# Order of projections and taps in the convolution stages of a four-layer state-space network

## What was changed

Only the convolution stages are touched. Projection 1 moves behind taps 0 on TensorE and goes to banks 3 to 5 like the others, so each projection now waits for the copy of the one ahead of it. TensorE's taps wait for the copy of their own chunk and no longer for that of the next. VectorE waits for the copy of the next chunk ahead of its tap 6. The wait for the weights of `project_x` moves behind projection 1. The order behind projection 2 stays.

```diff
             def bank_of(c):
-                if not conv:
-                    return 3 * (c % 2)
-                return 0 if c == 1 else 3
+                return 3 if conv else 3 * (c % 2)
...
+                                if tap == TAPS - 3 and d == 0:
+                                    dve.wait_ge(pad_made, min(c + 2, NCH))
                                 if t == 0:
                                     dve.wait_ge(cv_mm, c * NDB + d + 1)
...
                     def project_in(c):
                         pe.wait_ge(xn_made, (c + 1) * NCB)
-                        wait(pe, pad_made, (c if c > 1 else 0) if conv else c - 1)
+                        wait(pe, pad_made, c if conv else c - 1)
...
                     def taps(c):
-                        pe.wait_ge(pad_made, min(c + 2, NCH))
+                        pe.wait_ge(pad_made, c + 1)
...
                     project_in(0)
-                    project_in(1)
-                    if not last:
+                    if not conv:
+                        project_in(1)
                         pe.wait_ge(xw_loaded, 16)
-                    if not conv:
                         for c in range(NCH):
...
                     pe.wait_ge(tap_made, PT * NDB)
                     pe.wait_ge(border, 4)
                     taps(0)
+                    project_in(1)
+                    if not last:
+                        pe.wait_ge(xw_loaded, 16)
                     project_in(2)
```

## What the kernel has to compute

```python
x = x + layer(_gn(x), ...)              # group norm, then the layer, four times

xz = jnp.einsum('bhwc,oc->bhwo', x, in_proj_w)       # 192 -> 2 * 384
xi, z = jnp.split(xz, 2, axis=-1)
xi = jax.lax.conv_general_dilated(xi, conv_w, window_strides=(1, 1), padding='SAME',
                                  feature_group_count=D_INNER, ...) + conv_b[None, :, None, None]
xi = jax.nn.silu(xi)
...
x_dbl = jnp.einsum('bkdl,kcd->bkcl', xs, x_proj_w)   # parameters of the scan
```

## The kernel as it stood

| quantity | value |
| --- | --- |
| time, median of 3 runs | 27776.43 us (27764.6 to 27779.45) |
| profiled execution, its own time | 27777.37 us |
| its span | 27775.6 us |
| mean granted TensorE clock | 0.983 |
| TensorE matmul busy | 26549.1 us (96%) |
| VectorE busy | 25760.6 us (93%) |
| GpSimd busy | 23393.2 us (84%) |
| ScalarE busy | 19518.1 us (70%) |
| L601 project_in, matmuls | x1536, 724.6 us |
| L480 VectorE's taps from SBUF | x1728, 1153.0 us, mean 747 ns |

### One profiled run, no edit

One profiled execution on the slowest core, in us unless ns is written; L12 is line 12 of the kernel. 1 busy time (PEld: TensorE's weight loads), 2 busy tenths in 40 slices (PEclk: granted clock), 3 DMA queues, 4 the chain that ended last, 5 costly groups with the idle time before them and its releaser, 6 DMA issues. The chain is left out here.

```text
span 27775.6 us, 602000 instructions
## 1 busy us (share of the span) xinstructions
PE 26549.1 (96%) x242880; PEld 20092.9 (72%) x242880; DVE 25760.6 (93%) x24446; ACT 19518.1 (70%) x38384; POOL 23393.2 (84%) x10688
## 2 busy tenths in 40 slices
PE   9999999998999999999899999999989999999998
PEld 6776775775777677577577767768857776775785
DVE  8998998997899899899789989989978998998997
ACT  6776775775677677577567767757756776775775
POOL 7996995994799699599479969959948996995994
PEclk9999999999999999999999999999999999999999
DMA  3332332331333233233133323323313332332331
GB/s 109 105 102 84 108 105 85 108 111 54 100 105 104 84 107 106 84 108 111 53 100 106 105 84 105 108 83 108 111 53 102 106 103 84 105 108 85 108 110 54
DMA packets 3556218, 2683.33 MB, mean 97 GB/s; under 512 B 3255588, under 2 KB 3258876, under 8 KB 3294920
## 3 DMA queue, kind: packets, MB, share of 16 engines
q1 hardware_dynamic: 481544, 2622.33, 26.2%
q10 hardware_dynamic: 3071872, 22.20, 6.3%
HBM read 2545.73 MB, written 111.15 MB: 96 GB/s over the span
## 5 line engine op out<-in xcount | busy, mean ns | idle before, releaser
L1069 POOL TENSOR_TENSOR regB<-regB,regA 128x1024 f32<-128x1024 f32 x9216 | 21493.1, 2375 | 524.6 <-ACT carry L929 496.3
L1032 DVE TENSOR_TENSOR_SCAN regB<-regB,carry,ps 128x512 f32<-128x512 f32 x16128 | 19033.4, 1256 | 74.6 <-PE ps L817 67.5
L940 ACT ACTIVATE regB<-regB,a_neg 128x512 f32<-128x512 f32 x18432 | 12176.6, 708 | 1.2 <-issue 0.3
L817 PE MATMUL ps<-regA,regB 64*128 64x128 f32 x147456 | 10744.6, 285 | 105.4 <-DVE regB L1032 59.2
L817 PEld LDWEIGHTS ps<-regA,regB 64*128 64x128 f32 x147456 | 9008.5, 188 | 2399.5 <-issue 2138.5
L831 PE MATMUL ps<-ident,regB 128*128 128x128 f32 x73728 | 10068.8, 280 | 352.2 <-POOL regB L1069 217.9
L831 PEld LDWEIGHTS ps<-ident,regB 128*128 128x128 f32 x73728 | 7938.8, 141 | 2216.0 <-issue 775.2
L929 ACT ACTIVATE carry<-regB 128x2 f32<-128x2 f32 x9216 | 1885.8, 205 | 5514.7 <-DVE regB L1032 4967.3
L1032 DVE TENSOR_TENSOR_SCAN regB<-regB,ps 128x512 f32<-128x512 f32 x2304 | 2602.4, 1198 | 383.4 <-PE ps L817 320.6
L1059 POOL TENSOR_TENSOR regB<-regB,u 128x512 f32<-128x512 f32 x1140 | 1614.8, 1416 | 0.0
L405 POOL TENSOR_TENSOR regB<-regB,u 128x512 f32<-128x512 f32 x12 | 15.2, 1266 | 1591.7 <-DVE regB L453 1591.7
(11 more groups left out here) (117 smaller groups left out, 14527.0 us busy)
## 6 DMA issues: line engine op xcount, KB each, us to landing
regA<-c SPq DMA_DIRECT2D x1536, 1024.0 KB, 4.6
regA<-eye SPq DMA_DIRECT2D x384, 2048.0 KB, 7.7
x_keep<-regA SPq DMA_DIRECT2D x16, 1536.0 KB, 12.5
regA<-x_keep SPq DMA_DIRECT2D x16, 1536.0 KB, 10.9
regB<-xd SPq DMA_DIRECT2D x128, 192.0 KB
pad<-x_in SPq DMA_DIRECT2D x10, 1536.0 KB, 15.9
regA<-x_in SPq DMA_DIRECT2D x8, 1536.0 KB, 10.9
xd<-regB SPq DMA_DIRECT2D x64, 192.0 KB
```

The lines of the kernel that those rows point to most:

```text
L817: mm = nc.tensor.matmul(b.rearrange("p (t s) -> p s t", s=2), dtuT[at, up, q, :], diag[at, cp, q, g], start=True, stop=True)
L940: nc.scalar.activation(decays[:, g % 2, s], dt[:, up, :], ACT.Exp, scale=a_neg[:, c[0], d, 2 * g + s:2 * g + s + 1]).then_inc(a_made, 1)
L1032: nc.vector.tensor_tensor_scan(ring[:, g % RING, s, way], decays[:, g % 2, s, way], b[:, s, way], 0.0 if begun else carry[:, d, at:at + 1] ...
L1069: nc.gpsimd.tensor_tensor(ring[:, g % RING], ring[:, g % RING], c_all[:, g], ALU.mult).then_inc(g_made, 1)
```

## On the chip

Change in run time: -0.15%.

With the change the kernel takes 27732.28 us (median of 21 runs, 27707.92 to 27756.1); the kernel before, timed beside it, takes 27776.35 us (median of 21 runs, 27751.3 to 27796.76). The ratio is 0.9985, with a 95% interval from 0.9978 to 0.9992: 44 us less, and between some 20 and 60 us by the interval.

What follows compares the result with a forecast made beforehand. The prediction left the scans, most of the run, unchanged and took VectorE to bound layer 2, TensorE layer 3. 4 images x (1.6 + 4.9 + 7.8) = 57 us, taken as 55, gave 27722 us, range 27702 to 27748.

Steps and rivals of the forecast that it cites:

- In layer 3, 5 x 1.55 = 7.8 us a stage.: Layer 3, bound by TensorE: of seven waits for projection copies two stay, five are hidden under taps; gain 7.8 us a stage.
- In layer 3, VectorE's new wait costs about 2 us in chunk 0, so nothing.: Layer 3, chunk 0: VectorE's new wait of about 2 us falls ahead of taps 1, so it costs nothing.
- In layer 1, taps 1 start where they did, gain 1.6 us.: Layer 1: projection 2 waits 1.5 us for copy 1, taps 1 start unchanged, VectorE ends chunk 1 earlier; gain 1.6 us.
- the way to a slower kernel: TensorE's clock falls after projection 0: some 10 us a stage lost against 5 gained, about 27835 us; slower by over 0.2%: 0.03.
- In layer 2, bound by VectorE, 4.9 us a stage.: Layer 2: VectorE, 16 us a chunk, sets the pace; taps 0 start some 5.1 us earlier; gain 4.9 us a stage.
- TensorE nearly as full as VectorE: End of layer 2: TensorE is nearly as full as VectorE, so part may be lost; 55 us taken instead of 57.
- The sum: All 12 convolution stages: 4 images x (1.6 + 4.9 + 7.8) = 57 us gained, taken as 55.

## Afterwards

### Why the prediction was right in its sum and wrong in its parts

The prediction was 27722 us with a range from 27702 to 27748; 27732.28 were measured. The main cause of the gain is in the four stages of layer 3: TensorE, which sets their pace, no longer waits after each projection for ScalarE's copy of that projection before it takes the taps of the chunk ahead. With the change in layer 3 alone the kernel was 34.7 us faster, with the whole change 44 us. With only the waits changed and the order left as it was, it was 62.9 us faster by the medians (53 by the ratio); with only the order changed and the waits left, 26.0 us slower, with an interval that just takes in no change. So the relaxed waits bring the gain. That moving projection 1 behind the first taps costs a part of it is read from the stages rather than from the times: it adds a pause ahead of projection 2, and a layer 3 stage is 9.7 us shorter with it and 13.0 without.

That the total fell so near the forecast was in part luck: 26 of the 57 us that it was added up from were to come from layers 1 and 2, where the kernel with these two layers alone gained 11.9 us, which its interval doesn't tell from nothing, and the profiled run of the whole change lost 7.

Point by point:

- **"In layer 3, 5 x 1.55 = 7.8 us a stage."** The mechanism held: of seven pauses two were left. The size was off: a stage became 9.7 us shorter on the mean (304.5 to 294.8). Each pause costs 1.81 us from start to start of the taps instead of the 1.55 in which the engine is idle, so 9.1 us for five; and TensorE's clock fell twice in each of the four stages before (in image 0, taps 0 and 5 took 9.66 and 9.69 us instead of 7.99) and once after (projection 2, 7.08 instead of 5.31), which gives 1.6 us back. The two make 10.7 us; up to VectorE's first operation of the output stage the four stages gained 10.4 on the mean, and the output stage behind it varies from 148.2 to 149.7 us between the traces.
- **"In layer 3, VectorE's new wait costs about 2 us in chunk 0, so nothing."** Right: 1.9 us, in front of a wait of 3.76 us for taps 1.
- **"In layer 1, taps 1 start where they did, gain 1.6 us."** This step failed. I had taken projection 2 at full clock, 5.15 us from start to start. Behind the new pause of 1.64 us it took 8.76 us in image 0, with a granted clock of 0.51, and VectorE's chunk 2 started 0.6 us later than before instead of 1.6 earlier. From the stage's start to the first scan operation nothing changed (158.7 and 158.6 us). In a kernel with the change in layers 1 and 2 alone the clock held in two of four such stages, and only these two gained, 5 us each. Nor does VectorE set the pace once the stage is under way: TensorE, with taps, projection and projection on at 5.15 us each, takes 15.45 us a chunk without a pause, VectorE 14, and before the change VectorE already waited for taps 5 and 6. That the clock could fall I had named as the way to a slower kernel, but weighed it as all or nothing. It fell in all four layer 1 stages of the profiled run, for one projection each.
- **"In layer 2, bound by VectorE, 4.9 us a stage."** This step failed in two places. The taps start only 2.6 us earlier and not 5.1 (22.0 and 19.4 us into the stage of image 0), since ScalarE builds the tap weights only when the stage's vectors have arrived, some 15 us into it; projection 0 is long done by then, and only one copy of 1.4 us and one normalisation stand between the old start and the new.

  And VectorE is not what ends the stage. Its last tap came 3.2 us earlier in image 0 (152.1 to 148.9), and the first scan operation at 195.1 instead of 194.8. Nor does VectorE set the pace in the middle of it. The forecast had TensorE nearly as full as VectorE; it has more to do: the projection on takes 10.3 us a chunk, and with taps and projection that makes 18.03 us without a pause, against VectorE's 16. At the end of the stage, with no projection left to do, each projection on waits for silu of its chunk, and silu waits on ScalarE for the copies of the chunk before, so the last ones follow each other at 13.4 us. The Trainium skill ("TensorE: Matmul & The Clock Gate", Architectural detail) says that ScalarE's queue is strictly first in, first out; the trace agrees, silu of chunk 6 starts at 4552.39 us in the trace before, next behind the last copy of chunk 5 (4551.96), though VectorE was done with chunk 6 at about 4544.3.

  The earlier start never reached the first projection on: in image 2, where behind the first taps no projection or taps ran slow, before or after, the taps began 3.0 us earlier (22.5 to 19.5), but projection 1 and the pause behind it now came after them, and the first projection on began at 51.2 us before and 51.5 after. The 1.8 us by which layer 2 became longer on the mean are those of images 1 and 3, where projection 2 took 8.78 us instead of 5.39. With the change in layers 1 and 2 alone it took 5.39 in all four, and the mean was 194.2 us against 194.5 before.
- **The sum.** 26 us of the 57 were to come from layers 1 and 2; in the profiled runs these lost about 7 us, and layer 3 gave 39 instead of 31. The median over 21 runs says 44 us, the two profiled runs 29; whether the clock fell in other stages in the runs that were only timed is not known.

When the clock falls behind such a pause is not chance within a layer. It goes with what projection 0, at the cold start of the same stage, took. In the three traces with projection 1 behind taps 0 in layer 1, projection 2 took 5.39 us where projection 0 had taken 7.36 to 7.44 us (3 stages), 8.76 where it had taken 7.56 (2), and 7.08 or 7.09 where it had taken 8.54 to 8.80 (7). In layer 2 it was 5.39 behind 7.43 to 7.60 (10) and 8.78 behind 8.63 and 8.64 (2); in layer 3 the other way about, 7.08 or 7.09 behind 7.45 to 7.63 (10) and 5.39 behind 8.64 and 8.83 (2). So where the clock rises at the start of a stage goes along with what happens at its second pause; what sets that rise stays open.

### What to carry to other kernels

Where an engine makes a tile and a second one has to copy it out, let the first engine's next work wait only for what it reads itself, and give the wait for the newest copy to the consumer that truly needs it, as late as it needs it; in a stage that the first engine paces, each such wait is paid in full. To see which engine paces, add up all that each does in one chunk: here TensorE had more to do in a chunk than VectorE in all three layers (15.45 against 14 us, 18.03 against 16, 12.88 against 12), once its projection on was counted where there is one. Count the pauses that a new order makes and not only the time by which the first result comes earlier: order and waits were one change here, and by the stages one half cost a part of what the other paid. And ask of each stage which engine's last work releases the next stage: 3 us gained on VectorE, at the middle of the chain, were worth nothing in layer 2.

### What the runs showed of the hardware

A pause of 1.64 us can be enough for TensorE's granted clock to fall, from 1.00 in the 7 us up to its end to 0.51 in the next 7: the 12 matmuls behind it then took 7.08 or 8.76 us, where 5.31 is usual. It doesn't always: with the same pause in the same execution they took 5.39 us, and in 36 stages of four traces which of these it was went, within a layer, with how long the cold projection 0 of the stage had taken. A pause of 1.55 us between projections and taps lengthened the period by 1.81 us (14.69 against 12.88). And two chips differed by 0.3% on the same kernel (27776.35 and 27867.46 us), more than all that was tried here moved it, which is why every kernel was timed against the kernel before on its own chip.
